# Choosing experts in three batches, and another order of work on ScalarE in the gate of a mixture of experts

**Profiler page.** The page is one execution under the profiler, slowest core; times in us unless marked ns, Lnnn a source line. Parts: engine busy times, 40 slices in busy tenths (PEclk is TensorE's granted clock), DMA queues, the critical chain, the costliest instruction groups (busy, mean ns, idle before and its releaser), DMA issues. The chain is left out here.

```text
span 1374.8 us, 25858 instructions
## 1 busy us (share of the span) xinstructions
PE 1060.2 (77%) x9306; PEld 742.5 (54%) x9306; DVE 810.2 (59%) x1696; ACT 699.4 (51%) x1570; POOL 541.5 (39%) x718
## 2 busy tenths in 40 slices
PE   6329888886689939999999999993782388788850
PEld 3127777775678825555555555551730277677640
DVE  5773333332378447888888888870568633333328
ACT  7514444343366406777777777782284243333320
POOL 3505566664355421221242232231144156566530
PEclk9659999999589957999999999997886699999985
DMA  8502222221857542333643643622063022222229
GB/s 269 161 5 81 81 81 85 83 81 63 281 156 232 174 90 67 82 86 77 133 103 77 128 100 89 120 55 77 5 189 119 24 75 84 81 81 85 81 93 320
DMA packets 95737, 149.67 MB, mean 109 GB/s; under 512 B 15744, under 2 KB 65664, under 8 KB 95616
## 3 DMA queue, kind: packets, MB, share of 16 engines
q1 hardware_dynamic: 81792, 110.25, 29.0%
q0 software_dynamic: 13824, 37.77, 8.5%
HBM read 90.81 MB, written 56.89 MB: 107 GB/s over the span
## 5 line engine op out<-in xcount | busy, mean ns | idle before, releaser
L1402 ACT ACTIVATE h_prob<-h_psS 128x512 f32<-128x512 f32 x576 | 313.0, 598 | 95.4 <-PE h_psS L1327 79.0
L1427 DVE TENSOR_REDUCE h_part<-h_psM 128x2 f32<-128x1024 f32 (+3 forms) x256 | 258.1, 1023 | 29.6 <-PE h_psM L1306 18.9
L1462 POOL TENSOR_SCALAR_AFFINE_SELECT h_prob<-h_prob 128x256 f32<-128x256 f32 x256 | 99.4, 406 | 318.8 <-ACT h_prob L1402 318.8
L549 PE MATMUL m_psG<-m_wgu,m_x_hi 128*128 x576 | 201.6, 432 | 0.4 <-issue 0.4
L527 POOL DMA_INDIRECT ys<-m_y,m_slot_u x144 | 142.2, 987 | 148.1 <-ACT m_y L614 117.0
L1354 PE MATMUL h_psO<-h_prob,a_VP 128*17 128x256 f32 (+3 forms) x3072 | 188.5, 333 | 9.3 <-ACT h_OT L1393 8.8
L521 POOL DMA_INDIRECT m_xg<-xn,m_slot_u x144 | 139.7, 970 | 114.6 <-SPq L514 69.3
L1306 PE MATMUL h_psM<-h_KT,h_QT 48*128 48x512 f32 (+3 forms) x768 | 167.2, 452 | 22.4 <-DMA h_QT<-a_QD 18.8
L549 PE MATMUL m_psY<-m_wdn,m_h_hi 128*128 x576 | 131.0, 309 | 63.8 <-DVE m_h_lo L637 57.2
L631 DVE TENSOR_TENSOR m_h<-m_act_g,m_psG 128x256 f32<-128x256 f32 x144 | 60.2, 418 | 176.3 <-ACT m_act_g L607 150.2
L607 ACT ACTIVATE m_act_g<-m_psG 128x256 f32<-128x256 f32 x144 | 56.2, 390 | 178.2 <-PE m_psG L549 160.4
(11 more groups left out here) (205 smaller groups left out, 1727.0 us busy)
## 6 DMA issues: line engine op xcount, KB each, us to landing
m_stage<-gate_up SPq DMA_DIRECT2D x16, 512.0 KB, 4.2
xn<-m_XN SPq DMA_DIRECT2D x16, 512.0 KB, 5.5
p_yg<-ys SPq DMA_DIRECT2D x16, 512.0 KB, 5.9
a_KD<-p_parts SPq DMA_DIRECT2D x32, 256.0 KB, 2.8
a_QD<-p_parts SPq DMA_DIRECT2D x32, 256.0 KB, 3.0
h_KT<-a_KD SPq DMA_DIRECT2D x64, 128.0 KB
h_QT<-a_QD SPq DMA_DIRECT2D x64, 128.0 KB
a_OD<-h_OT SPq DMA_DIRECT2D x128, 64.0 KB, 2.5
```

The lines of the kernel that those rows point to most:

```text
L549: m = pe.matmul(out, s[:, c, :], ww[:, bass.ds(at + c * width, width)], start=(n == 0), stop=(n == 3 * CC - 1))
L1402: act.activation(prob[k % NP][:, h, :], psS[x % NS][:, :], ACT.Exp).then_inc(s_read, 1)
L1427: m = dve.tensor_reduce(out, psM[k % NM][:, :, at:at + n], AX.X, ALU.max, negate=True)
L1462: m = pool.affine_select(block, block, [[0, 2], [1, P]], ALU.is_ge, 0.0, 0, -1)
```

**Timings so far.**

| what | value |
|---|---|
| median of 3 runs | 1379.78 us |
| profiled execution, its own time | 1376.59 us |
| its span | 1374.8 us |
| busy in the span: TensorE, VectorE, ScalarE, GpSimd | 77%, 59%, 51%, 39% |
| first gate | from the start to the first gather at 100.25 us |
| second gate | from about 996 us to the first gather at 1090.56 us |

**Computes.**

```python
x = layernorm(hidden).reshape(-1, h)             # 4096 x 256
logits = x @ gate_weight.T                       # 4096 x 8
probs = softmax(logits)
top_w, top_i = top_k(probs, 2)
top_w = top_w / clip(sum(top_w, -1), 1e-12)
primary_mask = zeros(8, bool).at[top_i[:, 0]].set(True)
sim = where(primary_mask[None, :], similarity_matrix, -inf)
best_j, best_sim = argmax(sim, -1), max(sim, -1)
expert_map = where(~primary_mask & (best_sim >= 0.7), best_j, arange(8))
rerouted = expert_map[top_i]                     # then the experts' products, weighted by top_w
```

**Change tried.** VectorE chooses in three batches, of 16, 8 and 8 tiles (`FROM`), and inverts the deviations in two halves of 16 tiles instead of eight groups of 4. ScalarE copies and scores come first in its loop, then the weights, then normalising, which starts five groups later; the last four groups are normalised after all weights. SyncE fetches and stores in an order to match. The first ranks are counted at the eighth group, the others after the loop. The buffers of the choices become 16 tiles wide. The arithmetic is the same.

```diff
-    W, G, RX = 4, 8, 3
-    NH, NQ, CH = NT // W, NT // G, 2 * NT // 8
+    W, RX = 4, 3
+    NH, CH = NT // W, 2 * NT // 8
+    FROM = (0, NT // 2, NT * 3 // 4, NT)
+    NQ, G = len(FROM) - 1, NT // 2
...
# SyncE
-                weights(1)
-                for h in range(NH):
+                for e in range(1, 4):
+                    weights(e)
+                store(0)
+                weights(4)
+                store(1)
+                weights(5)
+                store(2)
+                store(3)
+                weights(6)
+                weights(7)
+                for h in range(4, NH):
                     store(h)
-                    if 1 <= h < E - 1:
-                        weights(h + 1)
...
# TensorE
-                    if h >= 5 and h % 2:
-                        ranks((h - 5) // 2)
-                ranks(NQ - 1)
+                    if h == 7:
+                        ranks(0)
+                ranks(1)
+                ranks(2)
...
# ScalarE
-                def deviate(h):
-                    act.wait_ge(var_done, W * (h + 1))
-                    at = slice(W * h, W * h + W)
+                def deviate(i):
+                    act.wait_ge(var_done, NT // 2 * (i + 1))
+                    at = normals()[i]
...
-                    act.wait_ge(rs_done, 2 * (h + 1))
+                    act.wait_ge(rs_done, 2 * (h // (NH // 2) + 1))
...
-                for h in range(NH + 2):
-                    if h < NH:
-                        evacuate(h)
-                        deviate(h)
-                    if 1 <= h <= NH:
+                for h in range(NH):
+                    evacuate(h)
+                    if h >= 1:
                         across(h - 1)
-                        normal(h - 1)
                     if h >= 2:
                         high(h - 2)
+                    if h == 4:
+                        deviate(0)
+                    if h >= 5:
+                        normal(h - 5)
+                across(NH - 1)
+                deviate(1)
+                normal(NH // 2 - 1)
+                high(E - 2)
+                high(E - 1)
+                for h in range(NH // 2, NH):
+                    normal(h)
...
# VectorE
-                for h in range(NH + 1):
-                    if h < NH:
-                        measure(h)
-                    if h >= 1:
-                        invert(h - 1)
-                    if h == 4:
-                        choices(0)
+                for h in range(NH // 2):
+                    measure(h)
+                measure(4)
+                choices(0)
+                invert(0)
+                measure(5)
+                place(0)
+                measure(6)
+                measure(7)
+                low_places(0)
                 choices(1)
-                place(0)
-                low_places(0)
-                choices(2)
                 place(1)
                 low_places(1)
-                choices(3)
+                invert(1)
+                choices(2)
                 T(dve.tensor_tensor(gap[:, :], top[1][:, :], top[0][:, :], ALU.subtract))
                 dve.tensor_tensor(gap[:, :], gap[:, :], rstd[:, :], ALU.mult).then_inc(gap_done, 1)
-                place(2)
-                low_places(2)
-
                 dve.wait_ge(ranked, NQ)
```

More of the change, by code:

```diff
@@ L70, in gate @@
     NT, E, C, F, CC, NB = sh.NT, sh.E, sh.C, sh.F, sh.CC, sh.NB
-    W, G, RX = 4, 8, 3
-    NH, NQ, CH = NT // W, NT // G, 2 * NT // 8
+    W, RX = 4, 3
+    NH, CH = NT // W, 2 * NT // 8
+    FROM = (0, NT // 2, NT * 3 // 4, NT)
+    NQ, G = len(FROM) - 1, NT // 2
+    size = lambda q: FROM[q + 1] - FROM[q]
+    tiles = lambda q: slice(FROM[q], FROM[q + 1])
+    batch_of = lambda t: sum(1 for f in FROM[1:-1] if t >= f)
     ng, nd = CC * 2 * F, CC * C
@@ L127, in gate @@
         iota_e, iota_e8, iota_b, p_idx, ident = (consts[k] for k in ("iota_e", "iota_e8", "iota_b", "p_idx", "ident"))
-        over_e = lambda a: a.unsqueeze(2).to_broadcast([P, G, E])
-        over_t = lambda a: a.unsqueeze(1).to_broadcast([P, G, E])
+        over_e = lambda a, n: a.unsqueeze(2).to_broadcast([P, n, E])
+        over_t = lambda a, n: a.unsqueeze(1).to_broadcast([P, n, E])
         cols = lambda a: a.rearrange("p t k -> p (t k)")
+        TOT, ONE = 256, 320
         ones_b, upper_b, iota_fb = (consts[k] for k in ("ones_b", "upper_b", "iota_fb"))
@@ L143, in piece, with normals @@
             return h if h < 2 else h // 2 + 1
+        def normals():
+            return (slice(0, NT // 2), slice(NT // 2, NT))
         with nc.Block(f"{name}_gate") as block:
@@ L156, in load @@
                 def load(j):
-                    at = slice(W * j, W * j + W) if j < 2 else slice(G * (j - 1), G * j)
+                    at = slice(W * j, W * j + W) if j < 2 else slice(2 * W * (j - 1), 2 * W * j)
                     sp.dma_start(X[:, at, :], x_t[:, at, :]).then_inc(x_in[j], 16)
@@ L198, in back @@
                 def back(h):
-                    q = h // 2
+                    q = batch_of(W * h)
                     pe.wait_ge(lgt_done, h + 1)
@@ L203, in back @@
                     for t in range(W):
-                        at = ((h % 2) * W + t) * E
+                        at = (W * h + t - FROM[q]) * E
                         m = pe.transpose(logits[q % 2][:, at:at + E], lgT[h % 2][:, t * P:(t + 1) * P], ident[0:E, 0:E])
@@ L211, in ranks @@
                         pe.wait_ge(placed, q - 1)
-                    out = psR[q % 2]
+                    out, n = psR[q % 2], size(q)
                     flat = lambda a: a.rearrange("p t e -> p (t e)")
-                    pe.matmul(out[:, 0:G * E], upper_b[:, :], flat(count[:, G * q:G * q + G, :]), start=True, stop=False)
-                    for j in range(1, G):
-                        pe.matmul(out[:, j * E:G * E], ones_b[:, :], flat(count[:, G * q:G * q + G - j, :]),
+                    pe.matmul(out[:, 0:n * E], upper_b[:, :], flat(count[:, tiles(q), :]), start=True, stop=False)
+                    for j in range(1, n):
+                        pe.matmul(out[:, j * E:n * E], ones_b[:, :], flat(count[:, FROM[q]:FROM[q + 1] - j, :]),
                                   start=False, stop=False)
-                    m = pe.matmul(out[:, 0:G * E], ones_b[:, :], flat(carry[:, q, :, :]), start=False, stop=True)
+                    m = pe.matmul(out[:, 0:n * E], ones_b[:, :], flat(carry[:, q, 0:n, :]), start=False, stop=True)
                     if q == NQ - 1:
[L220 to L223, removed]
+                        pe.matmul(out[:, TOT:TOT + E], ones_b[:, :], carry[:, NQ, 0, :], start=True, stop=True)
+                        for i in range(2):
+                            m = pe.matmul(out[:, ONE:ONE + G * E], ones_b[:, :], oh[:, G * i:G * i + G, 0, :],
+                                          start=i == 0, stop=i == 1)
                     m.then_inc(ranked, 1)
@@ L238, in _ @@
                         back(h - 2)
-                    if h >= 5 and h % 2:
-                        ranks((h - 5) // 2)
-                ranks(NQ - 1)
+                    if h == 7:
+                        ranks(0)
+                ranks(1)
+                ranks(2)
                 for i in range(CH):
                     pe.wait_ge(p_made, i + 1)
-                    pe.wait_ge(lo_made, (8 * i) // (2 * G) + 1)
+                    pe.wait_ge(lo_made, batch_of(4 * i) + 1)
                     for a in range(8):
@@ L320, in measure, with invert @@
                         dve.bn_aggr(mv[:, t, :], stats[:, t, :]).then_inc(var_done, 1)
-                def invert(h):
-                    at = slice(W * h, W * h + W)
-                    dve.wait_ge(std_done, h + 1)
+                def invert(i):
+                    at = normals()[i]
+                    dve.wait_ge(std_done, i + 1)
                     dve.reciprocal(rstd[:, at], std[:, at]).then_inc(rs_done, 1)
-                    dve.wait_ge(rs_done, 2 * h + 1)
+                    dve.wait_ge(rs_done, 2 * i + 1)
                     dve.scalar_tensor_tensor(shift[:, at], mv[:, at, 0], -1.0, rstd[:, at], ALU.mult, ALU.mult
@@ L330, in choose @@
                 def choose(q, k, source):
-                    at = slice(G * q, G * q + G)
+                    at, n = tiles(q), size(q)
                     T(dve.tensor_reduce(top[k][:, at], source, AX.X, ALU.max))
-                    T(dve.tensor_tensor(eq[:, :, :], source, over_e(top[k][:, at]), ALU.is_equal))
-                    T(dve.scalar_tensor_tensor(cand[:, :, :], eq[:, :, :], -float(E), over_t(iota_e8[:, :]),
+                    T(dve.tensor_tensor(eq[:, 0:n, :], source, over_e(top[k][:, at], n), ALU.is_equal))
+                    T(dve.scalar_tensor_tensor(cand[:, 0:n, :], eq[:, 0:n, :], -float(E), over_t(iota_e8[:, :], n),
                                                ALU.mult, ALU.add))
-                    T(dve.tensor_reduce(least[:, :], cand[:, :, :], AX.X, ALU.min))
```

(46 more changed lines are left out.)

**Outcome.** Run time went up by 0.83%.

The changed kernel takes 1392.15 us (median of 10 runs, 1384.65 to 1396.13) against 1379.5 us before (10 runs, 1375.62 to 1385.99). The ratio is 1.0083, with an interval of 1.0058 to 1.0107. The forecast was 1379.5, between 1373 and 1386. Some executions come out longer whatever the kernel; the ratios and their intervals leave out those more than 1.5% above the fastest of their kernel, the medians hold all.

The account below looks back on a forecast made before the run. VectorE had set the gates' end; now a ScalarE chain of fetches behind stores stood against its earlier totals. First gate about 1.5 us later, second about 1.5 us sooner, sum nearly nothing: 1379.5 us, between 1373 and 1386.

Parts of the forecast that it names:

- The step that failed: Gate stages, VectorE: totals reached 2.5 us earlier in the first gate, up to 5.5 us earlier in the second.
- the sum of VectorE's own work: Gates, VectorE: one batch of eight (3.6 us) saved, less longer sixteen-tile work, the first places' wait and uncovered ranks.
- Its estimate for the second and third ranks: Gates: ranks of the second and third batches, no longer covered by other work, cost about 0.7 us each.
- The chain on ScalarE: First gate: fetches 19 us, groups 16.5, weights some 7, rest about 4; from 38 to near 84.5, ending about 1.5 us later.
- the 19 us forecast: Gates, ScalarE: fetches of the fifth, sixth and seventh weights wait behind stores, 6.3 us each, three cost 19 us.
- For the second gate the chain: Second gate, ScalarE: starts near 1026, ends near 1072 against 1071.47 before; the gate ends about 1.5 us sooner.
- the forecast that the sum is nearly nothing: Both gates together: first about 1.5 us later, second about 1.5 us sooner, so nearly no change.
- The named way to a slower end: Both gates: each of three fetches takes two microseconds longer, copies start late, 1386 us; chance of slower 0.33.

**Why the prediction was wrong.**

**The main cause.** The kernel took 1392.15 us instead of 1379.5 because GpSimd's subtractions for the weights' low parts hold up VectorE's low places (one-hot tiles in bfloat16, with which the sorted list of rows is inverted) when both run at once, and the new order puts the last three weights on top of them. Sixteen low places, 2.69 us when GpSimd is idle, took 9.02 us beside its last two weights, and the 64 of the first gate took 20.1 us instead of 12.7. With GpSimd's last three low parts cut to 16 of 512 columns, and every wait and fetch of the change kept, the 64 took 10.9 us and the kernel 1380.11 us, a ratio to before of 0.9999 (0.9974 to 1.0023) in place of 1.0083. In the second gate of that kernel VectorE reached the totals (the rows counted for each expert, after all batches are chosen) 63.87 us after the gate's first VectorE instruction instead of 73.26, 9.4 us sooner, and its low places ahead of them fell from 8.45 and 9.00 to 5.39 and 2.69 us, which is the same 9.4 us.

**The step that failed.** The prediction put VectorE's totals 2.5 us sooner in the first gate and up to 5.5 in the second. It had no term for what GpSimd's low parts cost VectorE, and gave no reason to put it at nothing, though the late fetches that it counted move these low parts. The totals came 9.6 us later in the first gate (85.07 against 75.49) and 2.9 us later in the second (73.26 against 70.33). With GpSimd's low parts cut they came 2.0 us sooner in the first (73.45) and 6.5 us in the second (63.87): the sum of VectorE's own work was right to about a microsecond, and the term left out was the time that GpSimd takes from it. Its estimate for the second and third ranks held too (0.7 us each; in the changed kernel VectorE waited 0.66 and 0.45 us for them). The missing term was to be seen in the trace before: sixteen low places took 2.69 us three times and 4.63 us once, and that once GpSimd was at work from their start at 62.97 until 65.27.

**The chain on ScalarE was nearly right and did not decide.** The prediction had ScalarE wait, in its order of work, for three fetches that stand behind stores of normalised groups, at 6.3 us each, and its chain of work end at 84.5 us in the first gate. From the end of a normalised group to the arrival of the weight behind its store the first gate took 49.39 - 42.16 = 7.2, 58.95 - 53.03 = 5.9 and 71.14 - 65.23 = 5.9 us, together the 19 us forecast. With GpSimd's work cut the scaled copies, which end the chain, began at 84.65; that this is so near is partly luck, because the chain began at 39.56 us and not at 38, and took 45.1 us and not 46.5. In the changed kernel the copies began at 90.12, held by VectorE: ScalarE waited 5.80 us for the last shifts, which VectorE makes, ahead of its last four groups. For the second gate the chain was put half a microsecond behind the kernel before; with GpSimd's work cut its copies began 72.46 us after the gate's first VectorE instruction against 75.38 before, so there the forecast was some 3 us too late. With that work cut the two gates together took 1.9 us less than before the change, close to the forecast that the sum is nearly nothing. What the late fetches do is to move GpSimd's last weight from 61.56 to 75.51 us. Fetched as soon as a buffer is free, the weights still met the low places, only others (11.60 and 2.69 us in place of 8.43 and 9.02), and the kernel took 1388.15 us, a ratio of 1.0049.

**The named way to a slower end was another.** It was fetches slower by two microseconds each, at 1386 us. The fetches came about as forecast, and the kernel was slower all the same.

**The wait for the first ranks is real but is not the loss.** VectorE waited 7.54 us there. With GpSimd's low parts cut it still waited 7.00 us, and the loss was gone. Filling 3.2 us of the wait with the measuring of the last two groups took 12.1 us off the two gates, not the 6.6 that the filled wait alone was expected to give: the second low places of the first gate then ended before GpSimd's seventh weight came (2.69 instead of 9.02 us), though other instructions met GpSimd in their place.

**The batches by themselves are innocent.** With the order of ScalarE and SyncE and the groups of 4 as before, and the batches of 16, 8 and 8, the kernel took 1376.15 us, a ratio of 0.9979 (0.9944 to 1.0014).

The Trainium skill, page "SBUF — State Buffer", section "Who interferes with whom", has VectorE and GpSimd share one pair of ports, held by one of them for a whole instruction, and names `tensor_scalar` and casts in their fast modes, and `tensor_tensor` with two inputs in SBUF, as those that can contend, the last with GpSimd's reads. The trace agrees: beside GpSimd the low places went from 2.69 to 9.02 us, and the 0.19 us `gap` subtraction of two SBUF tiles took 1.14. That the ports are the reason, and in which mode the low places ran, no run here shows. The page also has `tensor_reduce` never contend, and the trace agrees there too: in the first batch of the changed kernel the reduction to `m_least` took 0.29 us both at 32.85 and at 36.38 us with GpSimd at work, as it does with GpSimd idle (0.29 at 40.37 us in the kernel with the batches alone), while its neighbour `m_cand` took 1.24 at 35.10, against 0.29 at 1035.88 with GpSimd idle.

What stays open: how the 12.65 us divide between the low places and the other held-up instructions (the cast to `m_hi` in the first placing took 1.13 us instead of 0.17 as well). In the first gate the cut of the low parts does not part the two: there the first ranks came 1.07 us sooner, and the placing escaped GpSimd's fifth weight, which was left whole, so that some 3 us of VectorE's 11.6 are not due to the cut. The end of that gate does not hang on them, because ScalarE's chain set it.

**What to carry to other kernels.**

When a change moves work of GpSimd in time, lay its instructions in the timeline beside those of VectorE, and price each VectorE instruction by a row that was taken with GpSimd at work, where the two will meet. A group whose instances differ (2.69 three times, 4.63 once) says that something else costs time there; find out what before you move it. And a queue that serves fetches and stores in order hands the lateness of a store to the next fetch, and so to the engine that works on what it fetched.

**What the runs showed of the hardware that was not expected.**

GpSimd lost next to nothing in the collision: its six instructions from 71.84 to 79.21 us began every 1.22 us, as they do with VectorE idle (every 1.23 from 21.35 to 27.48), while sixteen instructions of VectorE went from 2.69 to 9.02 us. By an estimate from the undisturbed spacing (2.69 us for sixteen), four of these came before GpSimd began and six after it ended, so that some six got through in 7.37 us, about one for each of GpSimd's. So in this stretch the loss was not shared: VectorE bore it.
